# A write of zeros on GpSimd behind each gather of the edge phase

**Profile.** How to read it: one execution, slowest core, us unless ns; L and a number is a source line. 1 busy time by engine, 2 the same in 40 slices (tenths; PEclk the granted TensorE clock), 3 DMA queues, 4 the chain that set the end, 5 groups by cost and what they waited for, 6 DMA issues and landing times.

```text
span 1344.4 us, 23897 instructions
## 1 busy us (share of the span) xinstructions
PE 1080.3 (80%) x7032; PEld 851.6 (63%) x7033; DVE 894.0 (66%) x1856; ACT 666.2 (50%) x2365; POOL 716.4 (53%) x714
## 2 busy tenths in 40 slices
PE   8978567776767777676677777799599999999997
PEld 3445345555545555555555565567389999999996
DVE  4767767677777877777777768889944444444443
ACT  5532356667667776576676766557511111111111
POOL 4455555555555655555556554756055555445663
PEclk9997777778888978777878878897699999999999
DMA  6266666656766666567666665602744444655332
GB/s 211 94 180 189 195 196 192 202 183 178 221 189 206 193 194 204 179 202 210 198 199 198 174 208 142 202 5 92 256 119 118 100 100 95 184 150 130 53 52 28
DMA packets 112993, 215.77 MB, mean 160 GB/s; under 512 B 19403, under 2 KB 57211, under 8 KB 112891
## 3 DMA queue, kind: packets, MB, share of 16 engines
q0 software_dynamic: 47488, 132.68, 36.7%
q1 hardware_dynamic: 59973, 80.16, 18.4%
q10 hardware_dynamic: 5430, 1.73, 0.6%
HBM read 191.96 MB, written 22.54 MB: 160 GB/s over the span
## 4 chain that ended last, share of the span: by engine, by line
PE 49%; DVE 21%; issue 16%; another core or an unknown queue 9%; ACT 2%; DMA 1%; DVEq 1%; SPq 0%; POOL 0%; POOLq 0%
PE qe_ps L1920 13%; PE bank L1929 8%; PE qe_ps L1732 6%; DVE ring L881 6%; PE bank L1772 5%; PE bank L1920 4%; DVE acc L893 3%; PE qe_ps L1772 2%; DVE ring L875 2%; DVE score L887 2%; PE qe_ps L1837 1%; PE qe_ps L1650 1%; PE qe_ps L1909 1%; PE bank L1650 1%
## 5 line engine op out<-in xcount | busy, mean ns | idle before, releaser
L632 POOL DMA_INDIRECT ring<-kv_table,src_idx x440 | 421.0, 957 | 330.4 <-DVE ring L881 181.5
L1502 ACT ACTIVATE wv<-ring,wgt 128x64 f32<-128x64 f32 x1628 | 407.3, 338 | 52.9 <-remote 46.5
L1732 PE MATMUL qe_ps<-q,hot_t 128*128 x1320 | 237.1, 316 | 140.0 <-issue 87.6
L1732 PEld LDWEIGHTS qe_ps<-q,hot_t 128*128 128x128 bf16 x1320 | 134.6, 110 | 209.0 <-issue 179.3
L1772 PE MATMUL bank<-wv,hotf 128*128 128x260 f32 x588 | 188.6, 451 | 25.2 <-issue 18.8
L697 POOL DMA_INDIRECT out<-room,slot_i x64 | 119.2, 1863 | 154.9 <-DMA out<-room,slot_i 81.4
L1920 PEld LDWEIGHTS qe_ps<-xg_t,ring 128*128 128x128 f32 x1536 | 181.4, 192 | 4.9 <-issue 1.7
L1621 ACT ACTIVATE act<-qe_ps 128x512 f32<-128x512 f32 x64 | 38.2, 597 | 294.7 <-PE bank L1920 140.9
L875 DVE TENSOR_TENSOR ring<-ring,bank 128x1024 f32<-128x1024 f32 x110 | 133.3, 1212 | 75.8 <-remote 63.3
L1920 PE MATMUL qe_ps<-xg_t,ring 128*128 128x128 f32 x1536 | 182.0, 275 | 1.3 <-issue 0.7
L881 DVE TENSOR_TENSOR ring<-ring,qe_ps 128x512 f32<-128x512 f32 x220 | 148.8, 677 | 26.1 <-remote 18.2
(11 more groups left out here) (339 smaller groups left out, 1504.5 us busy)
## 6 DMA issues: line engine op xcount, KB each, us to landing
ring<-in_w SPq DMA_DIRECT2D x48, 512.0 KB, 7.1
t_row<-t_rows SPq DMA_DIRECT2D x55, 256.0 KB
d_row<-d_rows SPq DMA_DIRECT2D x55, 256.0 KB
ring<-kv_table,src_idx POOLq DMA_INDIRECT x440
kv_table<-ring SPq DMA_DIRECT2D x25, 256.0 KB, 2.0
out<-acc SPq DMA_DIRECT2D x26, 128.0 KB, 1.7
x_table<-ring SPq DMA_DIRECT2D x26, 128.0 KB, 1.9
ring<-in_x SPq DMA_DIRECT2D x12, 256.0 KB, 9.0
```

Of the source, the lines that this page charges most:

```text
L632: pool.indirect_dma_start(ring[:, u, place(g) * D:(place(g) + 2) * D], None, kv_table, bass.IndirectOffsetOnAxis(ap=src_idx[:, 4 * g + u:4 ...
L1502: ins = act.activation(wv[:, g % WV_N, u, h, 0:HD], v_rows(g)[:, u, h * HD:(h + 1) * HD], ACT.Copy, scale=w[:, col:col + 1])
L1732: ins = pe.matmul(q_ps[p % AHEAD][:, u * D:(u + 1) * D], hot_t[:, p // 4 % HB_N, hot_cols(p, u)], tile_of(q3, q_tiles[p % 4])[:, k * D:(k ...
```

**Timings so far.**

| what | before |
|---|---|
| device time, three runs | 1170.71, 1163.33, 1170.28 us (median 1170.28) |
| span of the profiled execution | 1344.4 us |
| edge phase in the profile (first gather to last relation sum) | about 85 to 837 us |
| busy share of the span: PE, DVE, ACT, POOL | 80%, 66%, 50%, 53% |
| GpSimd's gathers (L632) | 440, mean 957 ns |
| mean granted TensorE clock | 0.868 |

**Task.**

```python
mod_k = K[src] + 0.2 * rel[:, None, :]
scores = einsum('ehd,ehd->eh', Q[dst], mod_k) / D ** 0.5
ex = exp(scores - seg_max[dst])            # maximum over the edges of one destination
w = ex / segment_sum(ex, dst)[dst]
agg = segment_sum(w[:, :, None] * V[src], dst)     # 4 heads of 64
# then: output projection, layer norm, residual, gate, top 2 of 16 experts, their products
```

**Patch.** GpSimd writes zeros into a tile of 128 by 128 floats that nothing reads, after each gather of quads 4 to 109 (424 writes). The helper `c` is a chain: the write increments a semaphore when it is done, and GpSimd waits for that before its next instruction, so the next gather starts after the write has ended.

```diff
+        idle = sb("idle", [P, P])
...
             def gather(g):
                 a_red.wait(pool, g - DEPTH)
                 b_wv.wait(pool, 2 * (g + DEPTH - PLACES) + 1)
                 for u in range(4):
                     if u in (1, 2):
                         a_prod.wait(pool, 2 * (g - DEPTH) + 1 + u if g >= DEPTH else -1)
                     pool.indirect_dma_start(ring[:, u, place(g) * D:(place(g) + 2) * D], None, kv_table,
                                             bass.IndirectOffsetOnAxis(ap=src_idx[:, 4 * g + u:4 * g + u + 1], axis=0)).then_inc(got[g % 4], 16)
+                    if g >= DEPTH:
+                        c(pool.memset(idle[:, :], 0.0))
```

**Forecast.** The prediction took GpSimd's gathers to bound the edge phase after the change: 553 + 424 x 0.30 = 680 us against 570, at most 110 us more, cut to 65, giving 1235 us, range 1165 to 1285 us.

**After the run.** The edit cost 7.6% of the run time.

The changed kernel takes 1255.33 us (median of 4 runs, 1248.84 to 1257.06) against 1166.8 us for the kernel before beside it: 1.0756 times as long, 95% interval 1.0721 to 1.0791, so 88.5 us slower.

What follows compares the result with a forecast made beforehand.

Steps and rivals of the forecast that it cites:

- the real edge phase takes about 570 us: Edge phase, unprofiled: the 744 us profiled less the 174 us by which the profiled span exceeds the measured median.
- a write with its wait adds 0.30 us to a gather: Behind each gather on GpSimd: 0.20 us of write and 0.1 us idle before it, making 1.56 us each.
- The sum of 680 us: GpSimd's own work in the edge phase after the change: 553 + 424 x 0.30 us.
- the bound of 110 us: Most the edge phase could lose: GpSimd's 680 us of work against 570 us.
- 65 us: Loss forecast for the edge phase, in place of at most 110 us.
- the three reasons: For forecasting 65 us: gaps shorter without the profiler, gaps partly shared with the write, some of the 174 us outside this phase.
- 17 us of room: GpSimd's slack in the edge phase before the change: 553 us for all 440 gathers, against 570 us.
- The strongest way to the other side: Edge phase: crowded DMA causes VectorE's 195 us idle, spacing gathers recovers some; near 1145 us; faster by over 1%: 0.14.

Runs made afterwards that it cites:

- the wait alone: The changed kernel with each write replaced by an increment of the chain's semaphore and a wait for it: 1167.77 us, ratio 1.0024.

**Why the prediction was right.**

The forecast was 1235 us in a range of 1165 to 1285 us, slower; the kernel measured 1255.33 us. The main cause is that GpSimd, which starts the gathers, had almost no time to spare in the edge phase. The spacing of gathers that nothing holds grew from 1.25 to 1.45 us, and over 440 gathers the stretch from the first to the last grew by 82.7 us, from 570.4 to 653.1 us, of the 88.5 us measured. VectorE, which was busy nearly all of that phase before, now waits for the gathers: 95.7 us ahead of its relation sums, against 16.5 us in a second profile of the kernel before, whose span of 1171.4 us matches the measured time.

- **That the real edge phase takes about 570 us and not the 744 us of its profile: right.** The prediction took the whole excess of the profiled span (1344.4 us against 1170.28 us measured) out of the edge phase. A second profile of the unchanged kernel had a span of 1171.4 us, and its gathers took 570.4 us from first to last start. Without this step the first profile would have argued for no loss: it shows GpSimd waiting 181.5 us for VectorE, into which the writes would have fitted. In the second it waits 18.0 us there, and its gathers with their 0.305 us gaps fill 559 of 571 us. The excess was laid to the profiler, and that does not hold: the profiled executions of the unchanged kernel (second profile) and of the changed one took 1173.2 and 1256.11 us, within 0.5% of the medians of their kernels.
- **That a write with its wait adds 0.30 us to a gather: mis-sized, the term is 0.20 us.** The sum of 680 us counted the write's 0.20 us and 0.1 us of idle time on top of the 0.31 us gap of the gather. In the trace of the change the write is recorded from the end of the gather on and takes 0.23 us in the mean, and the gap ahead of the next gather is 0.27 in place of 0.305 us. In all, 97.9 us of writes less 14.8 us of idle time ahead of the gathers (152.2 to 137.4 us) is 83 us, which the phase shows. The Trainium skill ("Perfetto Trace Analysis", section "GPSIMD Engine Instruction") advises to time GpSimd's instructions by the spacing of their starts, because their reported durations don't compose. It fits this case: duration and idle time of a write, read in the set-up of the kernel and added to the gather's, gave 0.30 us, and the spacing of starts 0.20 us (1.25 to 1.45 us).
- **That the bound of 110 us should be cut to 65 us: one of the three reasons held.** The gap is partly shared with the write, and this is the 0.10 us by which the term above was too large, 42 us for 424 writes. The gaps are not shorter without a hold-up (0.30 us in the second profile as well), and the excess was all in the edge phase.
- **That GpSimd had 17 us of room (553 us of its own work in 570 us), which the writes would fill first: not borne out.** With 0.20 us for a write the prediction's sum gives 553 + 85 = 638 us, 68 us more than 570; the stretch grew by 82.7 us. What looked like room was about 9 us of gathers that take longer than the median (966 ns in the mean against 946 ns) and 12 us of idle time beyond the usual gaps. After the change that idle time is again 12 us (137.4 us less 6.0 us ahead of the first gather and 440 gaps of 0.271 us). Why the writes did not use it up stays open. The forecast came out 20 us low mainly by this. That it came so close was partly luck: the size of the cut was a guess that happened to match the error of the term.
- **The strongest way to the other side, that gathers spaced out hold up the other engines less and the time ends near 1145 us: fell.** The hold-ups were of one execution. In the second profile of before, VectorE is idle for 8.2 of 266 us, so there was next to nothing to win. The DMA share did fall, from 0.83 to 0.75 between 134 and 400 us, without a gain: VectorE had waited only 16.5 us for gathers in the whole phase.
- **What the runs showed beyond the prediction is the part of the wait.** With the same writes but the wait for each deferred to the next one, the kernel took 1199.04 us, so 56 us of the loss hang on the next gather waiting for the write. An increment by GpSimd's queue and a wait for it, without a write, cost nothing measurable (1167.77 us against 1164.73 us). It is the pair that costs: a write that nobody waits for runs beside half of the next gather's 0.30 us gap, and the wait puts them one behind the other. The gaps (0.16 us against 0.27 us behind the write) show this; what GpSimd does in that gap is not seen.
- **VectorE was not slowed by the writes.** Its products take 680 ns and its relation sums 1217 ns, against 679 and 1214 ns in the second profile of before. Both read one operand from SBUF and one from PSUM, the memory that TensorE writes its results to. The Trainium skill ("SBUF — State Buffer", section "Who interferes with whom") has it that a VectorE instruction with at most one SBUF input, outside its 2-port perf modes (which `tensor_tensor`, used for both, doesn't have), does not contend with GpSimd; these traces agree. Writes of one column still cost 38.6 us, which the bytes can't explain.
- **TensorE's clock is not the cause.** Its granted clock fell from 0.94 to 0.89 between 134 and 400 us, but VectorE was not waiting for TensorE: of VectorE's idle time in the profile of the change, 95.7 us end with a gather, and 2.6 us in the whole kernel with the sums of TensorE that it adds up by destination.

Two more things stay open: the gap of 0.50 us ahead of most gathers when two writes stand behind each, which is no part of the change, and what held up the first profiled execution of the kernel before.

**What to carry to other kernels.**

Before calling an engine's waits slack, compare the span of the profile with the measured time: an execution held up by 174 us showed GpSimd waiting 181.5 us for VectorE's products, where the second profile of the same kernel, as long as its measured time, has 18.0 us. An engine that only starts transfers can be as full as the engine that computes: take the spacing of back-to-back starts, gaps included (1.25 us for a gather, not 0.95 us), times their number, and hold it against the length of the stage. And a wait for the engine's own last instruction can cost more than the instruction does when nothing waits for it: here 56 us against 29 us, both for 424 writes.

**What the runs showed of the hardware that I had not expected.**

- A write of 128 columns costs the stream of gathers less than its own length (0.22 us in the trace, spacing grown from 1.25 to 1.34 us) when nothing waits for it, and nearly all of it (spacing 1.45 us) when the next gather does.
- A write of one column is recorded with 0.113 us (median) on GpSimd and one of 128 columns with 0.218 us, so about half of the wide one does not depend on its width.
- Gathers spaced further apart land sooner, with no use here. The median from issue to landing was 4.3 us with the wait alone, 4.0 us with one write for each quad, 3.6 us with the change and 3.4 us with two writes.
